# Second context attention: keys and values by three products of split parts, values laid out by parity

**Profiler page.** The page is one execution under the profiler, slowest core; times in us unless marked ns, Lnnn a source line. Parts: engine busy times, 40 slices in busy tenths (PEclk is TensorE's granted clock), DMA queues, the critical chain, the costliest instruction groups (busy, mean ns, idle before and its releaser), DMA issues.

```text
span 556.8 us, 12725 instructions
## 1 busy us (share of the span) xinstructions
PE 506.0 (91%) x5050; PEld 428.5 (77%) x5050; DVE 418.4 (75%) x1166; ACT 288.7 (52%) x588; POOL 116.9 (21%) x130
## 2 busy tenths in 40 slices
PE   5889999889899986999899999996899979999997
PEld 4668877677674865778778677775889879999897
DVE  3789899969775578546797699997896986874653
ACT  3257766351326875485342476772435245955650
POOL 0128653600010000000000399994000000000000
PEclk9979999599799997988999999999999999999999
DMA  8960000000020000400000910000020002242001
GB/s 266 417 256 3 3 2 2 2 2 0 1 77 1 1 2 1 98 1 1 2 2 1 374 80 1 2 2 1 2 78 1 2 2 77 77 152 77 0 2 39
DMA packets 8395, 29.36 MB, mean 53 GB/s; under 512 B 1808, under 2 KB 3472, under 8 KB 6032
## 3 DMA queue, kind: packets, MB, share of 16 engines
q1 hardware_dynamic: 8336, 28.55, 14.2%
HBM read 28.02 MB, written 0.52 MB: 51 GB/s over the span
## 4 chain that ended last, share of the span: by engine, by line
PE 67%; DVE 20%; ACT 6%; issue 3%; DMA 2%; SPq 1%; DVEq 0%; ACTq 0%
PE psum L568 23%; PE psum L549 14%; PE psum L610 7%; DVE RC L1583 5%; PE psum L596 4%; PE psum L580 3%; PE psum L630 3%; PE psum L713 3%; PE psum L559 2%; DMA RA<-in_q_w 2%; ACT RC L1122 2%; PE psum L662 1%; PE psum L540 1%; PE psum L727 1%; DVE PR L2007 1%
## 5 line engine op out<-in xcount | busy, mean ns | idle before, releaser
L1122 ACT ACTIVATE RC<-BIG,nbias 128x2048 bf16<-128x2048 uint16 x31 | 62.0, 2000 | 20.5 <-DVE nbias L1531 17.5
L1583 DVE TENSOR_SCALAR RC<-BIG,cand 128x2048 bf16<-128x2048 uint16 x93 | 70.6, 814 | 0.0
L580 PEld LDWEIGHTS psum<-onesb,RC 128*128 128x128 bf16 x1488 | 43.5, 97 | 14.5 <-issue 7.4
L580 PE MATMUL psum<-onesb,RC 128*128 128x1 bf16 x1488 | 45.8, 164 | 5.7 <-DVE RC L1583 4.0
L2193 POOL TENSOR_SCALAR PR<-PR,rinv 128x256 f32<-128x256 f32 x48 | 46.8, 988 | 11.6 <-DVE rinv L1740 11.5
L2165 POOL TENSOR_SCALAR PR<-PR,rinv 128x256 f32<-128x256 f32 x32 | 36.8, 1167 | 35.4 <-DVE rinv L1685 35.4
L1142 ACT ACTIVATE PR<-PR,nmx 128x256 f32<-128x256 f32 x64 | 32.0, 500 | 19.4 <-DVE nmx L1731 19.3
L549 PE MATMUL psum<-FT,RC 128*128 128x256 f32 x128 | 31.6, 401 | 3.6 <-DVE RC L1630 2.2
L549 PE MATMUL psum<-FT,RA 128*128 128x256 f32 x112 | 29.7, 419 | 3.4 <-ACT FT L1111 3.4
L1104 ACT ACTIVATE lnv<-mv,eps 128x2 f32<-128x2 f32 x20 | 5.8, 292 | 50.3 <-DVE mv L1436 47.0
L549 PE MATMUL psum<-CTX,RA 128*128 128x256 f32 x128 | 31.8, 394 | 0.0
(11 more groups left out here) (278 smaller groups left out, 1254.9 us busy)
## 6 DMA issues: line engine op xcount, KB each, us to landing
RA<-in_fw SPq DMA_DIRECT2D x8, 1024.0 KB, 4.9
RC<-in_ffn_w SPq DMA_DIRECT2D x2, 1024.0 KB, 11.6
RA<-in_lin_w SPq DMA_DIRECT2D x2, 1024.0 KB, 18.4
CTX<-in_ctx SPq DMA_DIRECT2D x1, 1792.0 KB, 16.2
rows<-in_rows SPq DMA_DIRECT2D x1, 1674.0 KB, 6.9
RB<-in_mask SPq DMA_DIRECT2D x2, 512.0 KB, 6.2
RC<-in_eq_w SPq DMA_DIRECT2D x1, 1024.0 KB, 4.8
RC<-in_ek_w SPq DMA_DIRECT2D x1, 1024.0 KB, 6.9
```

Of the source, the lines that this page charges most:

```text
L580: ins = pe.matmul(ps[:, q:q + 1], smask[:, q, i * P:(i + 1) * P], onesb[:], start=(i == 0), stop=(i == 15))
L1122: act.activation(smask[:, 0, :], KEY[:, 0, :], ACT.Sign, bias=nbias[:], accum_out=signs[:])\
L1583: dve.tensor_scalar(smask[:, q, :], key(q, phase), cand[:, q:q + 1], None, ALU.is_lt)\
```

**Starting point.**

| what | value |
|---|---|
| time, median of 3 runs | 564.47 us (563.43 to 564.54) |
| the profiled execution: its own time / its span | 558.63 us / 556.8 us |
| TensorE busy / VectorE / ScalarE / GpSimd | 506.0 / 418.4 / 288.7 / 116.9 us |
| mean granted clock of TensorE | 0.963 |
| second context attention, first scores to last product with values | 313.14 to 384.95 us |
| L1666 and L1663, VectorE, values of a batch emptied with masks | 2 x 332 ns and 351 ns |
| L1111, ScalarE, values of a batch emptied | 575 ns |
| L2193, GpSimd, half of a pair scaled | 974 ns, 6 of a batch |
| L1142, ScalarE, exponentials of a head | 500 ns, 8 of a batch |
| L1975 to L1977, VectorE, mask prepared | 1.2 + 2.3 + 0.2 us |
| L2212, GpSimd, low part of 128x512 | 1,277 ns |

**Computes.**

```python
def _L1_xattn_ref(query, key, value, mask, Wq, bq, Wk, bk, Wv, bv, Wo, bo):
    q = jnp.einsum('bsd,hdk->bhsk', query, Wq) + bq[None, :, None, :]
    k = jnp.einsum('bsd,hdk->bhsk', key, Wk) + bk[None, :, None, :]
    v = jnp.einsum('bsd,hdk->bhsk', value, Wv) + bv[None, :, None, :]
    scores = jnp.einsum('bhqk,bhmk->bhqm', q, k) / jnp.sqrt(jnp.asarray(D_K, q.dtype))
    scores = jnp.where(mask == 0.0, jnp.asarray(-1000000000.0, scores.dtype), scores)
    attn = jax.nn.softmax(scores, axis=-1)
    h = jnp.einsum('bhqm,bhmk->bhqk', attn, v)
    h = h.transpose(0, 2, 1, 3).reshape(query.shape[0], query.shape[1], N_UNITS)
    return h @ Wo + bo
...
x = x + _L0_ffn_ref(_layernorm(x, axis=-1), ...)
x = x + _L1_xattn_ref(_layernorm(x, axis=-1), ctx_1024, ctx_1024, mask_Bx1xSxS2_ff1, ...)
x = x + _L1_attn_ref(_layernorm(x, axis=-1), ...)
```

**Modification.** Weights and context of this attention are split in two parts, a high part rounded to the float32r type and the rest; a key or value tile is then the sum of three products of parts (high by high, high by low, low by high). ScalarE makes the high parts: the weights' and the first half of the context ahead of the second expert's activations, the second half between these. VectorE subtracts the low parts of the weights and of the first half of the context where it prepared the mask, and prepares the mask later, ahead of the second half's queries; GpSimd makes the low parts of the other half during batches 0 and 1. The values are written to a zeroed buffer in two instructions, even heads and odd heads apart, so that the product with the values gathers both heads in one PSUM tile: it has 32 matmuls of 64 columns in place of 16 of 128, and VectorE empties it with one addition. ScalarE also scales the second half of the third pair, which GpSimd did. The first two loads of expert weights of the last sublayer wait for the last value product, since their place holds the context's high part.

```diff
-    d_wq, d_wk, d_wv, d_wo = (part(RA, 512 * i, 2, 256) for i in range(4))
+    d_wq, d_raw_wk, d_raw_wv, d_wo = (part(RA, 512 * i, 2, 256) for i in range(4))
     d_mask = part(RB, 0, NB, SK)
+    d_ctx = [part(RAr, 2048, 2, NB * SK), CTXr]
+    d_kv_raw, d_kv = RA[:, 512:1536], [RAr[:, 6144:7168], RAr[:, 512:1536]]
+    d_wk, d_wv = ([part(w, 512 * i, 2, 256) for w in d_kv] for i in range(2))
...
+        finished(sp, ("dV", NB - 1))
         for e in range(NE):
...
+        def split_keys(i):
+            pe.wait_ge(S("d_w_low"), 1)
+            pe.wait_ge(S("d_ctx_low"), 1)
+            if i >= 4:
+                pe.wait_ge(S("d_ctx_late"), i // 2 - 1)
+            ps = claim(pe, ("dK", i)).rearrange("p (c n) -> p c n", c=2)
+            tok = slice(i * SK, (i + 1) * SK)
+            for c in range(2):
+                for k in range(2):
+                    ins = split_matmul(ps[:, c, :], lambda a: d_wk[a][:, k, c * P:(c + 1) * P],
+                                       lambda b: d_ctx[b][:, k, tok], k == 0, k == 1)
+            ins.then_inc(filled(("dK", i)), 1)
+
+        def split_values(i):
+            ps = claim(pe, ("dV", i)).rearrange("p (c n) -> p c n", c=2)
+            for kt in range(2):
+                tok = slice(i * SK + kt * P, i * SK + (kt + 1) * P)
+                for k in range(2):
+                    ins = split_matmul(ps[:, kt, :], lambda a: d_ctx[a][:, k, tok],
+                                       lambda b: d_wv[b][:, k, :], k == 0, k == 1)
+            ins.then_inc(filled(("dV", i)), 1)
...
                 for c in range(2):
-                    for kc in range(2):
+                    for n, (kc, g) in enumerate(((0, 0), (0, 1), (1, 0), (1, 1))):
                         for s in range(4):
                             j = 4 * c + s
-                            ins = pe.matmul(ps[32 * s:32 * s + 32, c * P:(c + 1) * P],
-                                            VB[:, b % 2, kc, 32 * j:32 * j + 32],
-                                            d_turned[b % 2][:, s, c * 256 + kc * P:c * 256 + (kc + 1) * P],
-                                            start=(kc == 0), stop=(kc == 1))
+                            at = c * 256 + kc * P + g * SQ
+                            ins = pe.matmul(ps[32 * s:32 * s + 32, c * SQ:(c + 1) * SQ],
+                                            d_values[:, b % 2, g, kc, 32 * j:32 * j + 32],
+                                            d_turned[b % 2][:, s, at:at + SQ],
+                                            start=(n == 0), stop=(n == 3))
...
-                        keys("d", d_wk, i + 1)
+                        split_keys(i + 1)
...
-                        values("d", d_wv, i)
+                        split_values(i)
...
+        def values_by_parity(b):
+            if b >= 2:
+                finished(act, ("dO", b - 2))
+            else:
+                act.wait_ge(S("d_zeros"), 1)
+            ps = finished(act, ("dV", b)).rearrange("p (m g n) -> p m g n", g=2, n=16)
+            for g in range(2):
+                dst = d_values[:, b % 2, g].rearrange("p c (m g n) -> p (c m) g n", g=2, n=16)
+                ins = act.activation(dst[:, :, g, :], ps[:, :, g, :], ACT.Copy)
+            ins.then_inc(taken(("dV", b)), 1)
...
                     if s == 3:
-                        values_of("d", b)
+                        values_by_parity(b)
+                        scale_last(b, 2)
                         scale_last(b, 3)
...
+        def high_context(i):
+            tok = slice(i * 2 * SK, (i + 1) * 2 * SK)
+            act.activation(d_ctx[0][:, :, tok], CTX[:, :, tok], ACT.Copy).then_inc(S("d_ctx_high"), 1)
+
         act.activation(warm[:], eps[:], ACT.Gelu_apprx_tanh)
+        act.wait_ge(S("ld_xk_w"), 16)
+        act.wait_ge(S("ld_xv_w"), 16)
+        act.activation(d_kv[0], d_kv_raw, ACT.Copy).then_inc(S("d_w_high"), 1)
+        high_context(0)
+        high_context(1)
         act.wait_ge(S("b1_perturbed"), 1)
         for h in range(NH):
             for f in range(4):
                 gelu(1, h, f)
+                if h == 0 and f % 2:
+                    high_context(2 + f // 2)
...
-        def attended(p, b, even, vb):
-            ps = finished(dve, (p + "O", b)).rearrange("p (c g n) -> p c g n", c=4, g=2)
...
+        def attended(p, b, vb):
+            ps = finished(dve, (p + "O", b))[:, 0:2 * SQ].rearrange("p (c n) -> p c n", c=2)
+            bias = cols[:, COL_AT[vb]:COL_AT[vb] + 2]
             dve.tensor_tensor(FT[:, :, b * SQ:(b + 1) * SQ], ps, each(bias, SQ), ALU.add)\
...
-        dve.wait_ge(S("ld_mask"), 32)
-        link(dve.tensor_scalar(d_mask, d_mask, 0.0, NEG, ALU.is_equal, ALU.mult))
-        link(dve.tensor_reduce(rany[:], d_mask, AX.X, ALU.max))
-        link(dve.tensor_scalar(rany[:], rany[:], 0.0, None, ALU.is_ge))
+        dve.wait_ge(S("d_w_high"), 1)
+        dve.tensor_tensor(d_kv[1], d_kv_raw, d_kv[0], ALU.subtract).then_inc(S("d_w_low"), 1)
+        dve.wait_ge(S("d_ctx_high"), 2)
+        tok = slice(0, 4 * SK)
+        dve.tensor_tensor(d_ctx[1][:, :, tok], CTX[:, :, tok], d_ctx[0][:, :, tok], ALU.subtract)\
+           .then_inc(S("d_ctx_low"), 1)
         add_expert(1, w_others, 0)
         norm_half(0, "d_z")
         add_expert(1, w_others, 1)
         statistics(1, X)
         queries("dq", 0, "xq_b", 0.25)
         normalise(1, X, Z, norms[0], "d_z")
+        dve.wait_ge(S("ld_mask"), 32)
+        link(dve.tensor_scalar(d_mask, d_mask, 0.0, NEG, ALU.is_equal, ALU.mult))
+        link(dve.tensor_reduce(rany[:], d_mask, AX.X, ALU.max))
+        link(dve.tensor_scalar(rany[:], rany[:], 0.0, None, ALU.is_ge))
         queries("dq", 1, "xq_b", 0.25)
         second_attention()
...
-                for pr in range(2 - s % 2):
+                for pr in range(1 if s else 2):
...
+            def low_context(i):
+
+                pool.wait_ge(S("d_ctx_high"), i + 1)
+                tok = slice(i * 2 * SK, (i + 1) * 2 * SK)
+                pool.tensor_tensor(d_ctx[1][:, :, tok], CTX[:, :, tok], d_ctx[0][:, :, tok], ALU.subtract)\
+                    .then_inc(S("d_ctx_late"), 1)
...
+                    if s == 3 and b < 2:
+                        low_context(2 + b)
...
+        written(pool, ("bwo", 1))
+        pool.memset(d_values, 0.0).then_inc(S("d_zeros"), 1)
         second_attention()
```

More of the change, by code:

```diff
@@ L300, in region @@
                 one("CTX", 2, NB * SK),
-                one("KQV", 4096))
+                one("KQV", 4096),
+                one("RA", 7168))
     with ExitStack() as earlier:
-        FV, FK, BIG, RB, RC, CTX, KQV = region(earlier, "", F32)
-    FVr, FKr, BIGr, RBr, RCr, CTXr, KQVr = region(ctx, "_r", F32R)
+        FV, FK, BIG, RB, RC, CTX, KQV, RA = region(earlier, "", F32)
+    FVr, FKr, BIGr, RBr, RCr, CTXr, KQVr, RAr = region(ctx, "_r", F32R)
     X = sb("X", [P, NT, D])
@@ L308, in _build @@
     FT = sb("FT", [P, 2, T])
-    RA = sb("RA", [P, 7168])
     PR = sb("PR", [P, 4, 512])
@@ L372, in _build @@
     QD = KQV[:, 2048:2560].rearrange("p (b c h n) -> p b c h n", b=2, c=2, h=2)
-    QP = KQV[:, 2048:2560].rearrange("p (b c g n) -> p b c g n", b=2, c=2, g=2)
+    QP = KQV[:, 1024:1536].rearrange("p (b c g n) -> p b c g n", b=2, c=2, g=2)
+    d_values = KQV[:, 2048:4096].rearrange("p (b g c n) -> p b g c n", b=2, g=2, c=2)
     a_wv, a_so, a_wq, a_wk, a_wcv, a_mo = (part(RA, 512 * i, 2, 256) for i in range(6))
@@ L504, in _ @@
         load(d_wq, "xq_w")
-        load(d_wk, "xk_w")
-        load(d_wv, "xv_w")
+        load(d_raw_wk, "xk_w")
+        load(d_raw_wv, "xv_w")
         load(d_wo, "xo_w")
@@ L699, in turned_pair @@
                     pe.wait_ge(S("d_scaled"), 4 * b + s + 1)
-                    if s > s0:
-                        pe.wait_ge(S("d_scaled_act"), 2 * b + s // 2 + 1)
+                    if s > 0:
+                        pe.wait_ge(S("d_scaled_act"), 3 * b + s)
                     turned_probs(("dPT", b, s), PR[:, s, :])
@@ L911, in _ @@
         ffn_out("c1", "c2", 1, 1, 4, c_hid[1], c_w2[1], [(1, 4)], lambda: d_turned_input(0))
-        loaded("xq_w", "xk_w", "xv_w")
+        loaded("xq_w")
         written(pe, ("dT", 0))
         fm(("dq", 0), d_wq, 0, FT, half[0])
-        keys("d", d_wk, 0)
+        split_keys(0)
         d_turned_input(1)
@@ L1421, in _ @@
         parts = [0]
-        scratch = KQV[:, 2048:4096]
+        scratch = KQV[:, 0:2048]
         def link(ins):
@@ L1650, in perturb_second @@
                 perturb(src, size, dst, spare, 1, "w2_perturbed")
-        def attended_first(b):
-            ps = finished(dve, ("aO", b))[:, 0:2 * SQ].rearrange("p (c n) -> p c n", c=2)
-            bias = cols[:, COL_AT["cv_b"]:COL_AT["cv_b"] + 2]
+        def attended(p, b, vb):
+            ps = finished(dve, (p + "O", b))[:, 0:2 * SQ].rearrange("p (c n) -> p c n", c=2)
+            bias = cols[:, COL_AT[vb]:COL_AT[vb] + 2]
             dve.tensor_tensor(FT[:, :, b * SQ:(b + 1) * SQ], ps, each(bias, SQ), ALU.add)\
```

(10 more changed lines are left out.)

**Estimate beforehand.** TensorE was taken to set the pace: 8.64 - 0.58 + 0.15 = 8.21 us a batch, 3.4 us less over eight, minus 0.8 for late ScalarE, mask and drain cancelling. Forecast 561.9 us, 8 times in 10 between 559.5 and 565.2.

**Outcome.** Run time went down by 0.54%.

| | before | after |
|---|---|---|
| median of 20 runs | 565.05 us (559.09 to 568.71) | 561.1 us (557.26 to 564.33) |
| ratio of the times, 95% interval | | 0.9946 [0.9922, 0.997] |
| profiled execution: its time / span | 558.63 / 556.8 us | 558.82 / 556.7 us |
| the attention's stretch in it (below) | 78.67 us | 75.86 us |

What follows compares the result with a forecast made beforehand.

Steps and rivals of the forecast that it cites:

- The price of the products: On TensorE, for keys and values: a split product costs 0.12 us, so twelve take 1.44 us in place of 1.73.
- The batch: In the attention's chain of waits: one batch goes from 8.64 us to 8.21, 0.43 us less.
- Eight batches' worth of gain: Over all eight batches of the attention: 0.43 us less for each, 3.4 us in all.
- GpSimd's dropped scalings pay for the context's low parts: On GpSimd in batches 0 and 1: one scaling of six goes, which covers making the low parts; no net cost.
- The 0.8 us that the forecast took off: On ScalarE in the batches: at 7.6 us of 8.21 it will sometimes be late, which costs 0.8 us.
- the slower kernel of 571 us: ScalarE keeps its waits for VectorE's maxima, a batch lasts 9.5 us, time about 571 us; slower in any way: 0.13.
- The late mask: Ahead of the first masking: the mask's preparation, moved there, may hold the first batch for about 0.5 us.
- The drain: At the attention's end: VectorE's shorter emptying gives back as much as the mask's preparation may cost, about 0.5 us.

**Why the prediction met the time although several of its terms were wrong.**

The forecast was 561.9 us, faster by 2.6 us, within 559.5 to 565.2. Measured were 561.1 us, with a ratio of 0.9946 [0.9922, 0.997].

**The main cause.** Keys and values as three products of split parts take 1.43 us of TensorE each where four float32 products took 1.73, and TensorE sets the pace of the middle of the attention: a batch fell from 8.64 us to 8.05. The attention is compared over one stretch, from the end of the second expert's last product to the end of its last product with values: 78.67 us before the change, 75.86 after. With the three products undone and the parity layout kept, a batch was back at 8.66 us, the stretch at 77.48 us and the time at 563.79 us, beside 564.5 us of the kernel before on that chip. Of the 2.81 us of the stretch, 1.62 thus come from the three products on top of the parity layout and 1.19 from the parity layout alone, nearly all of these from the end of the attention. The two need each other: with the parity layout undone and the three products kept, VectorE stood at the end of nearly every wait, in rounds of 7.9 to 8.25 us, the stretch was about 78.2 us without a fall of the clock in it (an estimate; 79.19 measured), and the time was 566.54 us, not faster than before at all.

**The price of the products: right.** 0.12 us for one split product was read from the next sublayer. Twelve take 1.43 us in the run, 1.44 were forecast.

**The batch: mis-sized, too long.** The forecast took 1.16 us for thirty-two small products with values, from sixteen in the first attention at 0.58 us. They took 1.03, against 1.01 for the sixteen wide ones before. So the batch is 8.05 us and not 8.21.

**Eight batches' worth of gain: wrong.** The forecast multiplied its gain of a batch by eight, 3.4 us. Up to the second product with values the changed kernel had gained nothing: that product starts 33.10 us into the stretch, against 33.04 before. The step that failed is the one that let GpSimd's dropped scalings pay for the context's low parts. A dropped scaling is 0.98 us, a low part 2.39 us, and one low part stands in each of the first two batches; the trace of the kernel before has 1,277 ns for a low part of half the size, and that was not put into the sum. GpSimd set the pace of the filling pipeline instead of TensorE, from 319 to 340 us. With its two low parts left out TensorE set the pace from 20.1 us into the stretch and not from 31.1, the stretch was 74.65 us and the time 560.65 us, beside 75.79 and 562.03 us of the changed kernel on the same chip. So 1.1 us of the stretch's gain went there. The Trainium skill, GPSIMD Engine Reference, section 3.1, gives 4,497 ns for an addition of 2,048 float32 elements a partition on GpSimd; the subtraction of 1,024 elements took 2,388 ns here, 53% of that, which agrees with it.

**ScalarE: no cost.** The 0.8 us that the forecast took off because ScalarE would sometimes be late was not seen. Its additions were 0.50 us for the scaling and 0.16 for the second copy of the values (0.4 were guessed). It paid out of its waits for VectorE's maxima, whose sum fell from 19.4 us to 13.8; so the slower kernel of 571 us that the forecast named, where ScalarE would keep all these waits, did not come.

**The late mask: right and smaller.** VectorE's first addition of the mask to scores came 8.15 us into the stretch, 7.96 before and 7.95 with the mask's preparation left out: 0.2 us, where 0.5 were forecast. VectorE prepares the mask while TensorE makes the queries that it would wait for (3.43 us of waiting in the kernel before).

**The drain: mis-sized, too small.** The forecast let the shorter emptying give 0.5 us back. From the sixth product with values to the end the stretch fell by 1.1 us, from 12.79 to 11.68 us, and to 11.69 with the parity layout alone. There TensorE has no keys to make, and VectorE's own chain is what lasts: two emptyings with masks held it for 0.8 us each before, and one of 0.26 us stands in it after.

The time was met because the errors cancel: the first batches gave nothing, the later ones and the drain more than their share. That the sum came out so close is luck.

**What to carry to other kernels.**

Multiply a gain of a steady batch only by the batches that are steady: the filling and the draining of a pipeline have other limits, and work that is put into the first batches of a third engine has to be added up there, against that engine's own rows. When the engine that sets the pace is made faster by 7%, look for the engine that is busy nearly all the time next to it (VectorE here, 9.79 us of 10) and lighten it in the same change; the faster products alone brought about 0.5 us of the stretch by an estimate, the lighter VectorE alone 1.2, both together 2.8. And an engine's idle time is not free room if its work stops a busy neighbour.

**What the runs showed of the hardware.**

- GpSimd can stop VectorE. Four VectorE additions with two operands in SBUF, 1.67 us together, took 5.86 us while GpSimd subtracted two tiles of 128x1024 in SBUF for 5.02 us. The Trainium skill, SBUF — State Buffer, section "SBUF: two separate sides", calls the port pair that the two engines share "an exclusive lock, not a bandwidth split", which covers VectorE's instructions with two SBUF inputs; this trace agrees, since two of the four additions took 2.6 us each, beside GpSimd's two of 2.5, and 4.19 us were lost in all. During the batches, where VectorE mostly empties PSUM, the same two subtractions took 2.4 us each.
- It works both ways: the first four small multiplications of GpSimd in the attention took 1.62 us before and 2.60 us after, where VectorE's late mask preparation ran beside them, and 1.62 us again with that preparation left out. GpSimd stood idle for 5.24 us behind them, so these four stand in no chain of waits.
- Sixty-four records of 64 columns (the product with values by parity) took 1.03 us and thirty-two of 128 columns 1.01: halving the width and doubling the count was nearly free.
- The granted clock fell to between 0.57 and 0.91 in short stretches in and behind the attention in the six later executions, at differing places. Behind the attention the three whose stretch was undisturbed took 1.4 to 1.8 us longer (173.2 to 173.6 us for 171.8) with that fall there, half of the gain discussed here.
